# Last chunk of the last attention in two pieces, and small scalings of a quantiser with constant tensors

## The diff under test

In `to_sum`, the part of the quantiser that VectorE runs, two tensor_scalar operations on the scales become a scalar_tensor_tensor and a tensor_tensor with constant tensors, where the operand has 92 partitions. The rows of chunk 3 are quantised in steps 1, 3, 5 and 7 of ffn 2, and what follows from them moves three steps back. In attention 3 the last chunk is worked on as two pieces of two groups: the first is transposed and projected within the last two steps of the attention. Routing of the other chunks starts its steps a step apart from before.

```diff
-X_QUANTISED = 5
+X_QUANTISED = 8
+def last_rows_at(k):
+    return k // 2 if k % 2 == 1 and k < 2 * G else None
...
+class Piece:
+    def __init__(self, n, chunk, g0, groups):
+        self.n, self.chunk, self.groups = n, chunk, groups
+        self.here = slice(g0, g0 + groups)
+        self.all = slice(G * chunk + g0, G * chunk + g0 + groups)
+        self.cols = slice(g0 * T, (g0 + groups) * T)
+LAST = NCHUNK - 1
+PIECES = [Piece(c, c, 0, G) for c in range(LAST)] + [Piece(LAST, LAST, 0, 2), Piece(LAST + 1, LAST, 2, 2)]
...
-    return tuple(chunk_from(2 * G + n) for n in range(5))
+    return tuple(chunk_from(2 * G + n) for n in (0, 1, 2, 3, 4, 5))
...
-                            if 1 <= k <= G:
-                                last_rows(k - 1)
+                            if last_rows_at(k) is not None:
+                                last_rows(last_rows_at(k))
...
-                        root(0)
-                        root(1)
-                        send_rows(0)
-                        root(2)
-                        send_rows(1)
-                        root(3)
-                        send_rows(2)
-                        send_rows(3)
+                        for p in PIECES:
+                            root_of(p)
+                            if p.chunk == 1:
+                                send_rows(PIECES[0])
+                            if p.chunk == 2:
+                                send_rows(PIECES[1])
+                        for p in PIECES[2:]:
+                            send_rows(p)
...
+                        if k == NGROUP + 1:
+                            piece_T(PIECES[LAST])
+                        if k == NGROUP + 2:
+                            piece_projected(PIECES[LAST])
...
-                    outputs_T(last)
-                    projected(last)
-                    expert_ranks(last - 1)
-                    rows_T(last)
-                    route_logits(last)
-                    expert_ranks(last)
+                    late, first, second = PIECES[LAST - 1:]
+                    piece_T(second)
+                    piece_projected(second)
+                    expert_ranks(late)
+                    rows_T(first)
+                    route_logits(first)
+                    rows_T(second)
+                    route_logits(second)
+                    expert_ranks(first)
+                    expert_ranks(second)
...
+                late, first, second = PIECES[LAST - 1:]
+                piece_T(second)
+                exponentials_of_logits(late)
+                stage_rows(first)
+                rows_T(first)
+                stage_rows(second)
+                rows_T(second)
+                exponentials_of_logits(first)
+                exponentials_of_logits(second)
...
-                    experts_of(last - 1)
-                    add_to_h(last, ("y", last), True)
-                    counts_in(last - 1)
-                    places(last - 1)
-                    norm_rows(last)
-                    logits_in(last)
-                    experts_of(last)
-                    counts_in(last)
-                    places(last)
+                    logits_in(late)
+                    experts_of(late)
+                    into_h_piece(first)
+                    statistics_of_piece(first)
+                    into_h_piece(second)
+                    statistics_of_piece(second)
+                    counts_in(late)
+                    places(late)
+                    norm_rows(first)
+                    norm_rows(second)
+                    logits_in(first)
+                    experts_of(first)
+                    logits_in(second)
+                    counts_in(first)
+                    places(first)
+                    experts_of(second)
+                    counts_in(second)
+                    places(second)
...
-                chain(v.tensor_scalar(sc_, am, 1.0 / 6.0, 1e-12, ALU.mult, ALU.max))
-                chain(v.reciprocal(iv, sc_))
-                chain(v.tensor_scalar(iv, iv, 1.0 - 2.0 ** -24, None, ALU.mult))
+                if parts == T:
+                    chain(v.scalar_tensor_tensor(sc_, am, 1.0 / 6.0, smallest[:, 0:nb], ALU.mult, ALU.max))
+                    chain(v.reciprocal(iv, sc_))
+                    chain(v.tensor_tensor(iv, iv, below_one[:, 0:nb], ALU.mult))
+                else:
+                    chain(v.tensor_scalar(sc_, am, 1.0 / 6.0, 1e-12, ALU.mult, ALU.max))
+                    chain(v.reciprocal(iv, sc_))
+                    chain(v.tensor_scalar(iv, iv, 1.0 - 2.0 ** -24, None, ALU.mult))
...
-                    elif k <= G:
-                        quantise_last_rows(k - 1)
+                    elif last_rows_at(k) is not None:
+                        quantise_last_rows(last_rows_at(k))
-                    if g == 0 and 0 < u < UNROLL - 1:
-                        bring(u + 1)
+                    if k in (G, X_QUANTISED + 1):
+                        bring(2 if k == G else 3)
```

More of the change, by code:

```diff
@@ L104, in chunk_from @@
         c, g = divmod(k - first, G)
-        return c if g == 0 and 0 <= c < NCHUNK - 1 else None
-    return tuple(chunk_from(2 * G + n) for n in range(5))
+        return PIECES[c] if g == 0 and 0 <= c < LAST else None
+    return tuple(chunk_from(2 * G + n) for n in (0, 1, 2, 3, 4, 5))
 def unit_lists():
@@ L137, in attn @@
             if routed:
-                turned, logits, _, chosen, _ = routed_at(k)
+                _, turned, logits, _, _, chosen = routed_at(k)
                 if turned is not None:
-                    yield ("rT", turned)
+                    yield ("rT", turned.n)
                 if logits is not None:
-                    yield ("l", logits)
+                    yield ("l", logits.n)
                 if chosen is not None:
-                    yield ("pre", chosen)
+                    yield ("pre", chosen.n)
+                if k == NGROUP + 1:
+                    yield ("oT", LAST)
+                if k == NGROUP + 2:
+                    yield ("y", LAST)
         last = NCHUNK - 1
         if routed:
-            yield from (("oT", last), ("y", last), ("pre", last - 1), ("rT", last), ("l", last), ("pre", last))
+            yield from (("oT", last + 1), ("y", last + 1), ("pre", last - 1), ("rT", last), ("l", last),
+                        ("rT", last + 1), ("l", last + 1), ("pre", last), ("pre", last + 1))
         else:
@@ L772, in last_rows, with send_rows, root_of @@
                         f2_last_x[:, g, :]).then_inc(x_quant, 1)
-            def send_rows(c):
-                if c == 0:
+            def send_rows(p):
+                if p.n == 0:
                     pool.wait_ge(loaded["zero"][0], loaded["zero"][1])
-                pool.wait_ge(rows_staged, c + 1)
-                pool.wait_ge(placed, c + 1)
-                for g in range(G):
+                pool.wait_ge(rows_staged, p.n + 1)
+                pool.wait_ge(placed, p.n + 1)
+                for g in range(p.here.start, p.here.stop):
+                    n = G * p.chunk + g
                     pool.indirect_dma_start(
-                        out=sorted_x, out_offset=bass.IndirectOffsetOnAxis(
-                            ap=place_of[:, G * c + g:G * c + g + 1], axis=0),
-                        in_=staged[c % 2][:, g, :], in_offset=None).then_inc(rows_sent[c % 2], 16)
+                        out=sorted_x, out_offset=bass.IndirectOffsetOnAxis(ap=place_of[:, n:n + 1], axis=0),
+                        in_=staged[p.chunk % 2][:, g, :], in_offset=None).then_inc(rows_sent[p.chunk % 2], 16)
+            def root_of(p):
+                pool.wait_ge(moments_ready.sem, moments_ready.at(p.n + 1))
+                chain(pool.tensor_tensor(var_eps[:, p.here], moments[:, p.here, 1], c_eps[:, p.here], ALU.add))
+                pool.tensor_tensor(rstd[:, p.all], var_eps[:, p.here], c_neg_half[0:T, p.here],
+                                   ALU.pow).then_inc(rstd_ready.up(), 1)
             out_bias = {"attn0": (b0[:, 1, :], "attn0"), "attn1": (b_ln, "attn1"),
@@ L919, in _, with rows_T, route_logits, expert_ranks @@
                 slots.emptied(pe, ("xT", 1))
[L921 to L925, removed]
+            def rows_T(p):
+                pe.wait_ge(rows_normed, p.n + 1)
+                pb = slots.take(pe, ("rT", p.n))
+                for g in range(p.here.start, p.here.stop):
                     for kb in range(KB):
[L927 to L941, removed]
+                        last = transpose_group(pb, xhat[:, p.chunk % 2, g, :], g, kb)
+                done(last, ("rT", p.n))
+            def route_logits(p):
+                slots.emptied(pe, ("rT", p.n))
+                pb = slots.take(pe, ("l", p.n))
+                for g in range(p.here.start, p.here.stop):
+                    for kb in range(KB):
+                        last = pe.matmul(pb[0:T, 0, E3 * g:E3 * g + E3], r_xT[:, kb, g * T:(g + 1) * T],
```

(133 more changed lines are left out.)

37 lines of the change are left out of this document (14 added, 23 removed).

## The program it belongs to

```python
# layer 2, feed-forward ("ffn 2")
def fp4_quant_dequant(x):
    xb = x.reshape(shape[:-1] + (shape[-1] // BLOCK, BLOCK))        # BLOCK = 16
    scale = jnp.max(jnp.abs(xb), axis=-1, keepdims=True) / 6.0
    scale = jnp.maximum(scale, jnp.float32(1e-12))
    idx = jnp.searchsorted(_MID, jnp.abs(xb / scale))
    return (_GRID[idx] * jnp.sign(xb) * scale).reshape(shape)
gate = fp4_linear(x, w_gate); y = fp4_linear(x, w_up)               # both sides quantised
h = jax.nn.silu(gate) * y
return fp4_linear(h, w_down)

# layer 3, end of the attention, then the experts
return y @ W_proj.T + b_proj                                        # added to h
route = jax.nn.sigmoid(x @ Wr + br)                                 # x: layer norm of h
max_prob = jnp.max(route, axis=1, keepdims=True)
max_ind = jnp.argmax(route, axis=1)
for e in range(n_experts):                                          # 8 experts
    mask = (max_ind == e)[:, None].astype(x.dtype)
    out = out + mask * (jax.nn.gelu(x @ W1[e], approximate=False) @ W2[e])
return out * max_prob
```

## Baseline

| | |
|---|---|
| median of 3 runs | 1192.7 us (1191.72 to 1192.89) |
| profiled execution | 1192.98 us, span 1191.2 us |
| TensorE matmuls (PE) | 1071.0 us busy, 90% |
| VectorE (DVE) | 814.1 us, 68% |
| ScalarE (ACT) | 472.9 us, 40% |
| GpSimd (POOL) | 198.6 us, 17% |
| ffn 2, steps 2 to 4, 760 to 780 us | PE 13.79, DVE 18.79, POOL 8.71 of 20 us |
| ffn 2, later steps, 800 to 820 us | PE 19.78, DVE 18.22, POOL 9.78 of 20 us |
| end of routing, 1030 to 1054 us | PE 5.13, DVE 5.43, POOL 9.70 of 24 us, TensorE clock 0.50 |
| experts, 1100 to 1120 us | PE 20.00, DVE 14.42 of 20 us, clock 1.00 |

### One profiled run, no edit

How to read it: one execution, slowest core, us unless ns; L and a number is a source line. 1 busy time by engine, 2 the same in 40 slices (tenths; PEclk the granted TensorE clock), 3 DMA queues, 4 the chain that set the end, 5 groups by cost and what they waited for, 6 DMA issues and landing times. The chain is left out here.

```text
span 1191.2 us, 22447 instructions
## 1 busy us (share of the span) xinstructions
PE 1071.0 (90%) x9410; PEld 868.4 (73%) x9410; DVE 814.1 (68%) x1570; ACT 472.9 (40%) x750; POOL 198.6 (17%) x171
## 2 busy tenths in 40 slices
PE   6799989989899999999999998789979889559997
PEld 4688866767555669788796977667747667459997
DVE  6877768868667755338465569989867777447674
ACT  3565553565322224123040241111137655236664
POOL 1101112300511100000000022344430102311111
PEclk9899999989999999999999999999988898679999
DMA  8860004000000000000000001000030000429992
GB/s 291 253 203 2 2 19 201 1 1 1 1 1 1 1 1 1 2 1 2 1 2 1 1 2 45 1 1 1 1 142 2 1 2 14 152 81 343 347 347 108
DMA packets 29077, 76.81 MB, mean 64 GB/s; under 512 B 5411, under 2 KB 22116, under 8 KB 23346
## 3 DMA queue, kind: packets, MB, share of 16 engines
q1 hardware_dynamic: 26274, 72.32, 16.8%
q0 software_dynamic: 2704, 3.06, 0.8%
HBM read 57.93 MB, written 18.40 MB: 64 GB/s over the span
## 5 line engine op out<-in xcount | busy, mean ns | idle before, releaser
L747 POOL TENSOR_TENSOR var_eps<-moments,c_eps 92x4 f32<-92x4 f32 x31 | 8.0, 257 | 618.7 <-DVE mean L1895 618.6
L1373 PE MATMUL ps<-work,w2a 128*128 128x368 f32 x256 | 80.3, 473 | 3.6 <-issue 3.6
L1373 PEld LDWEIGHTS ps<-work,w2a 128*128 128x128 f32 x256 | 48.3, 190 | 33.6 <-issue 4.2
L1904 DVE TENSOR_TENSOR h<-h,ps 92x1024 f32<-92x1024 f32 x20 | 24.3, 1215 | 52.5 <-PE ps L1385 24.2
L1562 ACT ACTIVATE work<-work 92x736 f32<-92x736 f32 x64 | 52.4, 819 | 18.6 <-DVE work L2056 18.4
L1002 PE MATMUL ps<-ident,work 92*92 92x92 f32 x512 | 52.5, 259 | 7.6 <-ACT work L1562 5.6
L1591 ACT COPY work<-ps 92x736 f32<-92x736 f32 x64 | 46.8, 770 | 31.2 <-PE ps L1002 30.8
L1413 PE MATMUL ps<-wf,work 128*92 128x256 f32 x192 | 48.3, 394 | 10.9 <-DVE h L2458 10.1
L1002 PEld LDWEIGHTS ps<-ident,work 92*92 92x92 f32 x512 | 45.7, 133 | 16.5 <-issue 7.7
L1214 PE MATMUL ps<-xT,wf 128*128 128x368 f32 x144 | 51.0, 496 | 0.0
L1413 PEld LDWEIGHTS ps<-wf,work 128*92 128x92 f32 x192 | 29.3, 163 | 26.7 <-issue 17.9
(11 more groups left out here) (344 smaller groups left out, 2776.2 us busy)
## 6 DMA issues: line engine op xcount, KB each, us to landing
w2a<-in_W SPq DMA_DIRECT2D x18, 1024.0 KB, 7.5
sorted_x<-zrow SPq DMA_DIRECT2D x108, 130.0 KB, 3.0
w<-in_W SPq DMA_DIRECT2D x10, 1024.0 KB, 6.1
wf<-in_W SPq DMA_DIRECT2D x10, 1024.0 KB, 8.0
w2a<-in_w2a SPq DMA_DIRECT2D x1, 4096.0 KB, 12.1
w2a<-in_w SPq DMA_DIRECT2D x2, 1280.0 KB, 5.3
work<-sorted_x SPq DMA_DIRECT2D x19, 130.0 KB, 4.9
wf<-in_wf SPq DMA_DIRECT2D x1, 2316.5 KB
```

Source lines behind the costliest of these rows:

```text
L1373: last = pe.matmul(pb[:, m, 0:CH], wt[:, j, m * P:(m + 1) * P], a2_uv[:, b, j, :], start=(b == 0 and j == 0), stop=(b == 1 and j == 7))
```

## On the chip

The kernel needs nearly the same time, 0.32% less.

The changed kernel takes 1188.9 us, the median of seven runs (1184.18 to 1189.76), the kernel before 1192.7 us (1190.6 to 1193.64). The ratio is 0.9968, with a 95% interval of 0.9955 to 0.9981: it is faster by 3.8 us in the medians and by 2.3 to 5.4 us in the interval. The forecast was 8.7 us.

A forecast was written before the change was run, and what follows sets the result against it. VectorE was taken to pace ffn 2's steps that quantise chunk 3, TensorE the later ones, and a chain the end of attention 3. Sum: 1192.7 - 4.5 - 4.2 = 1184.0 us; predicted 1184, range 1177.5 to 1190.

The forecast's parts named there:

- The constant tensors: In ffn 2's steps that also quantise chunk 3, two small scalings fall to about 0.2 us each: 4.5 us gained in all.
- What comes back: In those ffn 2 steps, 0.6 of 1.6 us returns because the large tensor_scalar starts while GpSimd works, leaving 1.0 us each.
- The spreading: In ffn 2, last rows over eight steps: about 8.6 us each instead of four of 10 and four of 7.5; counted nothing.
- The prediction's own way to a slower kernel: Late last rows stall ffn 2's steps 5 to 8 by 2 us each and routing eats the tail's gain: 1196 us.
- Its other half: At the end of attention 3, doubled routing operations eat the tail's gain; part of the slower case of 1196 us.
- The tail: End of attention 3, all a chain: half the projection and two sends leave the path, 4.2 us gained.
- The term for two sends fewer behind the last places: End of attention 3: only two of four sends, 1.49 us apart, still follow the last places, 3.0 us less.
- The term for the half of the projection: End of attention 3: half of the whole chunk's projection leaves the path, 3.2 us, of which about 2 us come back.

## Afterwards

### Why the prediction was wrong

The change was forecast to make the kernel 8.7 us faster: 4.5 us in ffn 2 from the constant tensors, nothing from the spreading, 4.2 us at the end of attention 3. It became 3.8 us faster (2.3 to 5.4). The main cause is that ffn 2, forecast to be 4.5 us shorter, is longer: from its second to its last multiplication of hidden values 127.79 us pass instead of 125.56, and 0.93 us more until its last addition. What makes the kernel faster is attention 3: its tail is 3.86 us shorter, and in the profiled execution the part ahead of the tail 4.62 us, which was in no term of the forecast. With the last rows quantised in steps 1 to 4 again, all else as after, ffn 2 is as long as before and the kernel takes 1184.5 us beside 1192.8, 0.9943 of it. That the changed kernel's 1188.9 us lie near the forecast's 1184 owes in part to this gain that nobody had counted.

**The constant tensors: this step failed outright.** The prediction read that tensor-tensor operations beside GpSimd keep their length, and expected the two scalings to fall from about 1.0 us to 0.2 us. In the step that it read, the tensor-tensor operations beside GpSimd had one operand in PSUM (0.88 us for the multiplication by the gate product); the others that kept their length there, the reciprocal (0.42 us) and the reduction (0.88 us), have one input. The new forms read two tensors from SBUF and take 1.00 and 0.97 us, no less than the 0.98 and 0.97 us of the old. With the constant tensors alone in the kernel before, the stretch of ffn 2 took 125.80 us against 125.56: the gain of 4.5 us is zero. A form that reads one tensor from SBUF (the same scaling with an unused accumulator) took 0.19 us beside GpSimd.

**What comes back: under-rated.** The prediction let 0.6 of 1.6 us return to a later operation. With the one-input form 1.1 us returned in each of the first two crowded steps: in one the next multiplication of two SBUF tensors grew from 0.89 to 1.99 us, in the other the large tensor_scalar that the prediction named from 0.52 to 1.59. The stretch of ffn 2 became 1.75 us shorter where 4 to 4.5 us were forecast. Even with a form that works, the term would have been too large by more than double.

**The spreading: forecast as neutral, in fact a loss.** The steps were reckoned at 8.6 us for eight, against four of 10 and four of 7.5; in the trace of the kernel before the four crowded steps take 10.0, 10.6, 10.6 and 14.4 us. Measured between multiplications of hidden values, four steps fell from 45.65 us (741.36 to 787.01) to 40.11 us (742.20 to 782.31), but the four behind them rose from 33.70 us (to 820.71) to 40.34 us (to 822.65), and the rest grew by another 1.1 us. That the moved transposition and load of chunk 3 cause the latter was not tested alone. VectorE's program quantises the rows ahead of the addition to `h` that frees the slot of TensorE's down projection. Before, TensorE waited at most 2.25 us there in all of ffn 2; after, once 5.07 us, and its next twelve matmuls took 5.63 us at a granted clock of 0.50 (1.2 GHz) instead of 2.96 us. In the same step two of VectorE's operations now fell beside GpSimd's and took 1.56 and 2.12 us, where they take 0.20 and 0.89 us alone. With the rows back in steps 1 to 4, all else as after, the stretch took 125.84 us again, 1.95 us less, and the part behind it 0.94 us less; the kernel took 0.9943 of the time before instead of 0.9968, which is 3.0 us. With the spreading alone in the kernel before the stretch took 129.53 us, though the median of that kernel, 1190.7 beside 1191.8 us, shows no loss. The prediction's own way to a slower kernel, the late rows stalling four steps that TensorE had set, by 2 us each, did happen, with 6.6 us in four steps. Its other half did not: the doubled routing operations did not eat the tail's gain.

**The tail: near in its sum.** 4.2 us were forecast and 3.86 us measured, from 37.09 to 33.23 us between the last output and the first expert rows. With the chunk as a whole again, all else as after, it was 36.60 us, and the kernel took 1190.5 us beside 1192.8. The term for two sends fewer behind the last places, 3.0 us, was right: from the last places to the first expert rows 8.55 us pass instead of 11.66. The term for the half of the projection, 3.2 us less about 2 us that come back, was too large: the last places are found 0.75 us earlier behind the last output than before (24.68 instead of 25.43 us), and 0.34 us earlier than with the whole chunk. The first piece was projected at 1018.73 us but added to `h` only at 1021.87, behind the choosing of chunk 2's experts in VectorE's program.

**The routing of the other chunks: overlooked.** The prediction left out that transpositions moved a step later. Before, TensorE stood idle for 2.37 us in chunk 0 until VectorE had normalised the rows:

```profile
944.47 0.85 PE L866 MATMUL ps<-ident,xhat 92*128 92x92 f32 x8 [2.37 <-DVE xhat L1869]
```

The windows of the kernel before show what followed (busy us of TensorE's matmuls and loads, VectorE, ScalarE and GpSimd, then the granted clock):

```profile
940.00:945.00 5.00, 2.42 (x49) 1.86 (x47) 4.89 (x10) 3.17 (x5) 0.32 (x1) 1.00 0.00 0
945.00:950.00 5.00, 5.00 (x66) 4.19 (x67) 3.35 (x5) 3.13 (x5) 0.00 (x0) 0.58 0.01 3
950.00:955.00 5.00, 5.00 (x32) 3.40 (x25) 0.28 (x1) 2.99 (x7) 0.00 (x0) 0.73 0.00 0
```

The clock fell behind the pause, and the sixteen matmuls for the values took 4.76 us, in the kernel after 3.69 us. The kernel after has no pause over 1.41 us there and no fall:

```profile
940.00:950.00 10.00, 8.18 (x146) 6.32 (x146) 9.61 (x23) 7.42 (x12) 1.21 (x2) 1.00 0.01 2
```

Between the additions of chunks 0 and 1, 32.38 us pass in the kernel after, and 32.38 and 32.39 us in the two variants that keep the later step. In the five executions with the early step it is 34.68 to 36.54 us, 2.3 to 4.2 us more: 34.68 to 34.92 us in the three where the matmuls for the values took 3.69 us all the same, and 36.53 and 36.54 us in the two where they took 4.85 and 4.76. This is shown for chunk 0 only. From there to chunk 2's addition the later step does not help in most of them: 34.19 to 34.31 us with the later step, but 30.28, 33.17, 33.35, 33.98 and 38.01 us with the early one. Over both stretches the three executions with the later step take 66.58 to 66.69 us; of the five with the early step four take 2.2 to 6.1 us more and one 1.4 us less. Up to the last output the former need 134.95 to 135.73 us and the latter 133.58 to 141.64 (before: 140.35), so one execution of each does not fix how much of the 4.62 us the step is worth. In the whole kernel it does not show clearly: with the early step alone put back the kernel took 1189.05 us beside 1191.84, 0.9982 of it (0.9967 to 0.9997), where the kernel after has 0.9968 (0.9955 to 0.9981).

**What stays open.** The stretches of one execution each add up to the measured 3.9 us, but not the medians of all variants: the constant tensors alone, without effect in ffn 2, lowered the median by 2.4 us (ratio 0.9967 to 0.9998), the one-input form lowered it by 6.7 us (1185.2 beside 1191.8) where ffn 2 gained 1.75, and undoing the pieces cost 0.0009 of the ratio, 1.1 us, though the tail grew by 3.4 us. The clock's falls ahead of and in attention 3 differ between executions of one program, and the runs cannot tell how much of such differences they make.

### What to carry to other kernels

Before a form is changed to evade GpSimd, find an instruction with the new form's operands, two from SBUF or one from PSUM, beside a GpSimd operation in the trace, and read its length there. A small instruction that is freed of such a wait can hand it to the next one that GpSimd holds (here 1.1 of 1.6 us came back), so only the rest is gained. When work is moved to steps that another engine sets, look at what stands behind it in its own program: here an addition that frees a PSUM slot. With 3 us of work put ahead of it TensorE waited 5.07 us, and its next twelve matmuls ran at a granted clock of 0.50.

### What was not expected of the hardware

- VectorE's instruction with an accumulator output is not held by GpSimd: 0.19 us for 92x44 plus 0.08 us for reading the accumulator, where the plain tensor_scalar took 0.98 us and the two-input form 1.00 us.
- Five executions with a wait of 2.37 or 2.38 us in TensorE's program, until rows are normalised, needed 2.3 to 4.2 us more for that chunk than three without it; in the kernel before the granted clock was 0.58 and 0.73 in two stretches of 5 us behind it. In the chunk behind it, four of the five needed 0.2 to 4.0 us less than the three, and one 3.7 us more.
- One program on one core scattered by 6.8 us over 48 runs on two chips (1189.15 to 1195.96).
